# A second block whose composed weight and products use seven half-size products, in two passes over feature halves

### What is the reference?

```python
def _compose_weight(logits, A, B):        # A: (256, d_in, 64), B: (256, 64, d_out)
    vals, idx = jax.lax.top_k(logits, 32)
    w = jax.nn.softmax(vals)
    return jnp.einsum('k,kir,kro->io', w, A[idx], B[idx])
...
W1 = _compose_weight(fc1_logits, fc1_A, fc1_B)      # 1024 x 4096
W2 = _compose_weight(fc2_logits, fc2_A, fc2_B)      # 4096 x 1024, inner size 32 * 64 = 2048
h = jax.nn.gelu(jnp.einsum('bsd,df->bsf', x, W1))
return jnp.einsum('bsf,fd->bsd', h, W2)
...
x = x + _layernorm(_L0_attn_ref(_layernorm(x), ...))
x = x + _layernorm(_L0_ffn_ref(_layernorm(x), ...))
```

### Which lines change?

Each 2 x 2 block product C = A B of the second composition, of the up-product and of the down-product is formed from seven half-size products instead of eight. Sums of the operand blocks (`s1`, `s2`, `s4`, a difference in place, and likewise of B) are made ahead on VectorE in bf16, and the outputs are put together by one ScalarE copy and five VectorE additions in f32, three of the seven products being added up onto PSUM banks that others began. An up-job is a pair of feature tiles of 128 by 2 x 256 tokens (28 matmuls of 256 columns); a down-job is a pair of token tiles by 1024 outputs (56 matmuls of 512 columns), as is a composition job. Since the sums need room, the second block goes over the tokens twice, each time with half of the 4096 features: the first pass stores its partial output to DRAM, the second loads it and adds it on GpSimd, where the residual is added too. The gelu now comes in four instructions of 256 columns per job. Half of W2 is stored to DRAM and loaded for the second pass. The gathers of the composition are issued earlier, and begin in the last group of the stage before.

```diff
+    w2r = [arena(f"w2r{i}", 4096, BF16, 56 + 8 * i) for i in range(4)]
+    w2t = [arena(f"w2t{i}", 4096, BF16, 88 + 8 * i) for i in range(3)]
+    w1r = [arena(f"w1r{i}", 4096, BF16, 160 + 8 * i) for i in range(4)]
+    w1s = [arena(f"w1s{i}", 4096, BF16, (120, 136, 144)[i]) for i in range(3)]
+    gT = arena("gT", 4 * 2048, BF16, 0)
+    gT4 = gT.rearrange("p (t b m) -> p t b m", t=4, b=16)
+    pb = [arena(f"pb{i}", 2048, F32, 16 + 8 * i) for i in range(3)]
...
+    bX, bY, bZ = [psC[:, 0:512], psA[:, 0:512]], [psC[:, 512:1024], psA[:, 512:1024]], [psD, psE]
...
+    def job(G, k):
+        return 16 + 10 * G + k
+    def pair_tile(G, p, h):
+        return pb[(2 * G + p) % 3][:, h * 1024:(h + 1) * 1024]
+    def cells(J):
+        if J < 16:
+            o = [w2r[i][:, J * 512:(J + 1) * 512] if J < 8 else wst2[J % 2][:, i * 512:(i + 1) * 512] for i in range(1, 4)]
+            return cr[J % 2], cu[J % 2], cw[J % 2], o[0], o[1], o[2], 512
+        G, k = (J - 16) // 10, (J - 16) % 10
+        if k < 8:
+            return qr[J % 2], qu[J % 2], qw[J % 2], qu[J % 2], qr[J % 2], qw[J % 2], 256
+        a, b = pair_tile(G, k - 8, 0), pair_tile(G, k - 8, 1)
+        return b[:, 0:512], a[:, 512:1024], b[:, 512:1024], a[:, 512:1024], b[:, 0:512], b[:, 512:1024], 512
...
+            def add_pt(u):
+                J = job(8 + u // 4, 8 + u // 2 % 2)
+                e.wait_ge(s_pt[u % 2], 16 * (u // 2 + 1))
+                e.wait_ge(*s_c11.at(J + 1))
+                e.wait_ge(*s_c12.at(J + 1))
+                e.tensor_tensor(tile5(u), tile5(u), pt[u % 2], op=ALU.add).then_inc(*s_pa.up())
+            def add_x1(u):
+                e.wait_ge(s_yn5, u + 1)
+                e.wait_ge(s_x1r[u % 2], 16 * (u // 2 + 1))
+                e.tensor_tensor(tile5(u), tile5(u), x1r[u % 2], op=ALU.add).then_inc(s_out, 1)
+            def rstd5(u):
                 rstd1(mv2[u % 2], s_var5, u + 1, s_rs5)
+            for g in range(8):
+                if g >= 1:
+                    for u in (4 * g - 4, 4 * g - 3):
+                        rstd5(u)
+                        add_x1(u)
+                    rstd5(4 * g - 2)
+                add_pt(4 * g)
+                if g >= 1:
+                    add_x1(4 * g - 2)
+                add_pt(4 * g + 1)
+                if g >= 1:
+                    rstd5(4 * g - 1)
+                add_pt(4 * g + 2)
+                if g >= 1:
+                    add_x1(4 * g - 1)
+                add_pt(4 * g + 3)
+            for u in range(28, NT):
+                rstd5(u)
+                add_x1(u)
...
-            for g in range(NG):
-                e.wait_ge(s_xnT[g % 2], 16 * (g // 2 + 1))
-                for fb in range(32):
-                    j = g * 32 + fb
-                    if j >= 4:
-                        e.wait_ge(s_ge, j - 3)
-                    for c in range(8):
-                        o = (fb // 4) * 4096 + c * 512 + (fb % 4) * 128
-                        mm = e.matmul(fcb[j % 4], w1c_b[:, o:o + 128], xnT[g % 2][:, c * 512:(c + 1) * 512],
-                                      start=(c == 0), stop=(c == 7))
-                    mm.then_inc(s_f3, 1)
-                for i in range(4):
-                    u = 4 * g + i
-                    if u >= 2:
-                        e.wait_ge(s_yn5, u - 1)
-                    for fb in range(32):
-                        if i == 0:
-                            e.wait_ge(s_ge, 32 * g + fb + 1)
-                        for n in range(2):
-                            mm = e.matmul(psAB[u % 2][:, n * 512:(n + 1) * 512],
-                                          gT[:, fb * 512 + i * 128:fb * 512 + (i + 1) * 128],
-                                          w2c_b[:, fb * 1024 + n * 512:fb * 1024 + (n + 1) * 512],
-                                          start=(fb == 0), stop=(fb == 31))
-                    mm.then_inc(s_y, 1)
+            def prod(bank, n, lhs, rhs, first, done, last=None):
+                k = rhs.shape[-1] // n
+                for i in range(k):
+                    if last is not None and i == k - 1:
+                        e.wait_ge(*last)
+                    mm = e.matmul(bank[:, 0:n], lhs(i), rhs[:, i * n:(i + 1) * n], start=(first and i == 0),
+                                  stop=(i == k - 1), skip_group_check=not first)
+                mm.then_inc(*done.up())
...
+            def prod6(q):
+                if q >= 2:
+                    e.wait_ge(*s_c21.at(q - 1))
+                e.wait_ge(*s_tb.at(2))
+                e.wait_ge(*s_sa.at(4 * q + 2))
+                prod(bY[q % 2], 512, cols(sA[q % 2][1]), tb2, True, s_p6)
...
+            def prod4(q):
+                e.wait_ge(*s_tb.at(4))
+                e.wait_ge(*s_cw.at(q + 1))
+                prod(bY[q % 2], 512, raw(q, 1, 128), tb4, False, s_p4)
+            def prod3(q):
+                e.wait_ge(*s_sa.at(4 * q + 4))
+                e.wait_ge(*s_c22.at(q + 1))
+                prod(bZ[q % 2], 512, cols(sA[q % 2][2]), resw2[:, 12288:16384], False, s_p3)
...
+            for q in range(1, 16):
+                if q >= 2:
+                    prod1(q)
+                prod6(q)
+                prod4(q - 1)
+                prod5(q)
+                prod3(q - 1)
+                if q >= 2:
+                    prod2(q)
+                prod7(q)
+            def quad1(G, i):
+                J = job(G, i)
+                e.wait_ge(*s_c11.at(J - 1))
+                if i == 0:
+                    if G % 8 == 0:
+                        e.wait_ge(s_w1l, 128 * (G // 8 + 1))
+                    e.wait_ge(s_xnT, 32 * (G + 1))
+                prod(bX[J % 2], 256, wtile(w1r[0], i), xq[0], True, s_p1)
...
+            for G in range(16):
+                if G == 0:
+                    quad1(0, 0)
+                    quad6(0, 0)
+                    prod4(15)
+                    quad5(0, 0)
+                    prod3(15)
+                else:
+                    quad6(G, 0)
+                    quad5(G, 0)
+                    pair4(G - 1, 1)
+                    pair3(G - 1, 1)
+                quad2(G, 0)
+                quad7(G, 0)
+                for i in range(1, 8):
+                    quad1(G, i)
+                    quad6(G, i)
+                    quad4(G, i - 1)
+                    quad5(G, i)
+                    quad3(G, i - 1)
+                    quad2(G, i)
+                    quad7(G, i)
+                pair1(G, 0)
+                quad4(G, 7)
+                quad3(G, 7)
+                pair2(G, 0)
+                pair1(G, 1)
+                pair6(G, 0)
+                pair5(G, 0)
+                pair7(G, 0)
+                pair2(G, 1)
+                pair4(G, 0)
+                pair3(G, 0)
+                pair6(G, 1)
+                pair5(G, 1)
+                if G < 15:
+                    quad1(G + 1, 0)
+                pair7(G, 1)
...
+            def sum_b2():
+                b11, b21, b12, b22 = (resw2[:, i * 4096:(i + 1) * 4096] for i in range(4))
+                v.wait_ge(s_r2, 8)
+                v.wait_ge(s_f2, NT)
+                v.tensor_tensor(tb1, b12, b11, op=ALU.subtract).then_inc(*s_tb.up())
+                v.wait_ge(*s_tb.at(1))
+                v.tensor_tensor(tb2, b22, tb1, op=ALU.subtract).then_inc(*s_tb.up())
+                sum_a2(0)
+                v.tensor_tensor(b12, b22, b12, op=ALU.subtract).then_inc(*s_tb.up())
+                v.wait_ge(*s_tb.at(2))
+                v.tensor_tensor(tb4, b21, tb2, op=ALU.subtract).then_inc(*s_tb.up())
...
+            def add_u(J):
+                r, u, w, o12, o21, o22, n = cells(J)
+                v.wait_ge(*s_cr.at(J + 1))
+                v.wait_ge(*s_p6.at(J + 1))
+                v.tensor_tensor(u, r, bY[J % 2][:, 0:n], op=ALU.add).then_inc(*s_cu.up())
+            def add_w(J):
+                r, u, w, o12, o21, o22, n = cells(J)
+                v.wait_ge(*s_p7.at(J + 1))
+                v.tensor_tensor(w, r, bY[J % 2][:, 0:n], op=ALU.add).then_inc(*s_cw.up())
+            def add_22(J):
+                r, u, w, o12, o21, o22, n = cells(J)
+                v.wait_ge(*s_p5.at(J + 1))
+                v.wait_ge(*s_cw.at(J + 1))
...
+            def add_21(J):
+                r, u, w, o12, o21, o22, n = cells(J)
+                v.wait_ge(*s_p4.at(J + 1))
+                v.tensor_tensor(o21, r, bY[J % 2][:, 0:n], op=ALU.add).then_inc(*s_c21.up())
+            def add_12(J):
+                r, u, w, o12, o21, o22, n = cells(J)
+                v.wait_ge(*s_p3.at(J + 1))
+                v.wait_ge(*s_cu.at(J + 1))
+                v.tensor_tensor(o12, u, bZ[J % 2][:, 0:n], op=ALU.add).then_inc(*s_c12.up())
...
+            def sum_g(G, p):
+                n = 4 * (2 * G + p)
+                ta, tb = (gT[:, t * 2048:(t + 1) * 2048] for t in (2 * p, 2 * p + 1))
+                a11, a12, a21, a22 = ta[:, 0:1024], ta[:, 1024:2048], tb[:, 0:1024], tb[:, 1024:2048]
+                s1, s2, s4 = sG[p]
+                if p == 0:
```

(322 more changed lines are left out.)

305 lines of the change are left out of this document (206 added, 99 removed).

### Where does the old version spend its time?

How to read it: one execution, slowest core, us unless ns; L and a number is a source line. 1 busy time by engine, 2 the same in 40 slices (tenths; PEclk the granted TensorE clock), 3 DMA queues, 4 the chain that set the end, 5 groups by cost and what they waited for, 6 DMA issues and landing times.

```text
span 2502.2 us, 30492 instructions; the slowest of 8 cores (2475.8 to 2502.2 us)
## 1 busy us (share of the span) xinstructions
PE 2308.4 (92%) x10606; PEld 1049.8 (42%) x10820; DVE 916.2 (37%) x1546; ACT 769.6 (31%) x1027; POOL 362.7 (14%) x444
## 2 busy tenths in 40 slices
PE   2599999998399999999999699999999999999998
PEld 1234444443144444444444344444444444444443
DVE  6556666654456566656664000001001010100101
ACT  4343333322344344434443211222121312212130
POOL 1221112100113222322223111000000000000000
PEclk8777999999799999999999899999999999999999
DMA  7773566446954443444337844211112110111101
GB/s 192 184 207 93 123 126 131 114 114 180 239 135 136 131 123 111 142 131 118 89 119 235 219 73 90 57 34 51 51 34 68 34 68 24 61 43 42 50 18 51
DMA packets 166567, 265.33 MB, mean 106 GB/s; under 512 B 107665, under 2 KB 107665, under 8 KB 162321
## 3 DMA queue, kind: packets, MB, share of 16 engines
q1 hardware_dynamic: 147122, 198.35, 26.9%
q0 software_dynamic: 14688, 56.63, 12.2%
q10 hardware_dynamic: 4608, 8.39, 0.9%
HBM read 210.90 MB, written 67.11 MB: 111 GB/s over the span
## 4 chain that ended last, share of the span: by engine, by line
PE 85%; DMA 7%; DVE 3%; issue 2%; POOL 1%; ACT 1%; SPq 1%; DVEq 0%; POOLq 0%; ACTq 0%
PE psC L750 9%; PE psA L761 9%; PE psB L761 9%; PE psD L608 8%; PE psC L689 6%; PE psA L704 6%; PE psB L704 6%; PE psB L533 4%; PE psE L750 4%; PE psD L750 4%; PE psA L533 4%; PE psC L734 4%; PE psD L689 3%; PE psE L689 3%; PE psE L734 2%
## 5 line engine op out<-in xcount | busy, mean ns | idle before, releaser
L770 DVE BATCH_NORM_STATS2 st<-psA 128x6 f32<-128x512 f32 x16 | 11.2, 699 | 785.4 <-PE psA L761 785.4
L750 PE MATMUL psC<-xnT,w1c_b 128*128 128x512 bf16 x1004 | 230.1, 379 | 2.2 <-ACT w2c_b L1234 1.2
L761 PE MATMUL psA<-w2c_b,gT 128*128 128x512 bf16 x1004 | 222.4, 379 | 1.1
L761 PE MATMUL psB<-w2c_b,gT 128*128 128x512 bf16 x1003 | 222.4, 379 | 1.1
L608 PE MATMUL psD<-blk,resw 128*128 128x512 bf16 x869 | 218.1, 407 | 2.0 <-ACT wst L1115 0.8
L412 POOL TENSOR_TENSOR mva<-mva,powc 128x1 f32<-128x1 f32 x64 | 48.8, 762 | 1133.7 <-DVE mva L787 1133.7
L689 PE MATMUL psC<-h2T,w1a_b 128*128 128x512 bf16 x753 | 173.3, 381 | 4.3 <-DMA h2T<-h2row 3.6
L704 PE MATMUL psA<-w2a_b,mT 128*128 128x512 bf16 x752 | 168.0, 379 | 2.1 <-ACT mT L1218 0.7
L704 PE MATMUL psB<-w2a_b,mT 128*128 128x512 bf16 x752 | 167.5, 379 | 0.8
L1044 DVE SCALAR_TENSOR_TENSOR prel<-prel 128x512 f32<-128x512 f32 x192 | 134.0, 716 | 64.4 <-ACT prel L1213 64.2
L750 PEld LDWEIGHTS psC<-xnT,w1c_b 128*128 128x128 bf16 x1024 | 100.1, 98 | 122.2 <-issue 1.6
(11 more groups left out here) (178 smaller groups left out, 2768.1 us busy)
## 6 DMA issues: line engine op xcount, KB each, us to landing
xs<-x SPq DMA_DIRECT2D x32, 512.0 KB, 5.3
xb_scr<-xs SPq DMA_DIRECT2D x32, 512.0 KB, 3.7
xa<-xb_scr SPq DMA_DIRECT2D x32, 512.0 KB, 4.0
xr<-xb_scr SPq DMA_DIRECT2D x32, 512.0 KB, 4.6
xo<-x SPq DMA_DIRECT2D x32, 512.0 KB
x_scr<-x SPq DMA_DIRECT2D x32, 512.0 KB, 5.6
x1r<-x_scr SPq DMA_DIRECT2D x32, 512.0 KB, 4.2
out<-fo SPq DMA_DIRECT2D x32, 512.0 KB, 2.9
```

Source lines behind the costliest of these rows:

```text
L750: mm = e.matmul(fcb[j % 4], w1c_b[:, o:o + 128], xnT[g % 2][:, c * 512:(c + 1) * 512], start=(c == 0), stop=(c == 7))
L761: mm = e.matmul(psAB[u % 2][:, n * 512:(n + 1) * 512], gT[:, fb * 512 + i * 128:fb * 512 + (i + 1) * 128], w2c_b[:, fb * 1024 + n * 512:fb ...
L770: v.bn_stats(st[p][:, 0:6], src[:, 0:512]).then_inc(*dv.up())
```

### What were the times without the change?

| what | value |
|---|---|
| median of 3 runs | 2491.87 us |
| the profiled execution | 2503.77 us, span 2502.2 us |
| TensorE busy | 2308.4 us, 92% of the span |
| VectorE, ScalarE, GpSimd busy | 916.2, 769.6, 362.7 us |
| 1900 to 2502 us (second block): TensorE, VectorE, ScalarE busy | 588.84, 67.56, 123.92 us of 602 |
| granted clock from 1400 to 2490 us | 0.99 to 1.00 |

### What happened to the run time?

Slower: a run takes 0.72% more time than it did.

The changed kernel takes 2502.57 us (median of 12 runs) beside 2488.64 us before (12 runs, measured beside it): 1.0072 times the time, interval 1.0046 to 1.0097. In some executions of any of these kernels the cores of one die run at a lower granted clock and take some per cent longer; the ratios and comparisons here leave those out, which is why 1.0072 is not the quotient of the two medians. So it is slower by 0.7%, where 2410 us was forecast.

The account below looks back on a forecast made before the run. TensorE was taken to bound the kernel where the change acts; 2491.9 - 138 - 12 + 10 + 45 + 15 = 2412 us. It predicted 2410 us, range 2370 to 2465 us.

Parts of the forecast that it names:

- 640 of 5120 matmuls of 512 columns: Up-products and composition on TensorE: the seven-product form drops an eighth of the matmuls, worth 138 us, all on the path.
- The fear of exposed weight loads: Up-products 256 columns wide with a weight load each: a few ns exposed on 3584 matmuls, costing 10 us.
- the 45 us for TensorE's waits on VectorE: Matmuls wait for VectorE: 2 us per each of 16 groups, 0.1 us per each of 128 up-jobs, 45 us.
- The statistics: Second pass, eight of 0.70 us on VectorE: up to 39 us a group becomes 45 us, beside 48.3 us of TensorE.
- its 28 us of matmuls: Composition: 28 us less from dropped matmuls, within the 138 us for all 640.
- 12 us of a wait of 19.1 us inside it: Composition: the wait mostly goes with earlier gathers, though VectorE's first operand sums come in its place; 12 us won.
- The end was to grow by 15 us: After the last product, four tiles' partial sums and residuals queue on GpSimd at 2.39 us a tile: 15 us more.
- The strongest way to a slower kernel: VectorE's 45 us per group plus dependent waits bound it at some 60 us, ending near 2550 us; slower by over 1%: 0.06.

### Why was the prediction wrong?

**The main cause.** In the second pass GpSimd adds a stored partial output and a residual to each tile, and does so just when VectorE forms the bf16 sums of the next group's tokens. VectorE's operations on two SBUF tensors stood until GpSimd's additions ended: 2.84, 2.23 and 2.65 us instead of 0.68 us. TensorE, waiting for an output addition that comes behind them on VectorE, stood 4.1 us in each of six groups. A group of 512 tokens with half of the features mostly took 58.7 us instead of the 49.1 us of the first pass, where the kernel before needs 55.2 us. With GpSimd's additions merely moved behind those sums and all work kept, the group took 52.5 us and the kernel 2462 and 2464 us, instead of some 2500 us.

The Trainium skill has this rule in "SBUF — State Buffer", section "Who interferes with whom": an instruction of VectorE with two inputs in SBUF contends with a GpSimd instruction that reads SBUF, and the one that comes second stands still for the whole of the other. The trace agrees: each held-up sum ended 0.54 to 0.56 us after a GpSimd addition, and with one operand from PSUM VectorE took its usual 0.67 us inside a GpSimd addition.

**What was right.** 640 of 5120 matmuls of 512 columns were to go, 138 us at 0.215 us each. They went: in the first pass a group took 49.1 us, against 48.3 us for its 224 matmuls' worth. The fear of exposed weight loads was too large: four products of 256 columns follow each other in 0.437 us, 0.109 us each, so the 3584 narrow ones cost some 5 us over 1792 wide ones of 0.2155 us, not 10.

**The step that failed** is the 45 us for TensorE's waits on VectorE, spread evenly as 2 us for each of 16 groups and 0.1 us for each of 128 up-jobs. It took the cost of an operation from places in the trace where the other engine was quiet, and both passes as alike. For the second block, on the slowest core:

| term | us |
|---|---|
| 512 matmuls of 512 columns fewer | -110 |
| second pass above the first (7 intervals: 406.7 - 7 x 49.1) | +63 |
| turn between the passes (68.9 - 49.1) | +20 |
| first group, where VectorE also makes the sums of W2 | +6 |
| 16 groups, 49.1 us each instead of (883.8 - 110) / 16 = 48.34 us | +12 |
| last composition products, now inside this stretch | +3 |
| measured change on this core | -6 |

Against the 45 us stand 63 + 20 + 6 + 12 = 101 us in the second block alone, some 5 us of it the narrow products'. TensorE's recorded waits there add up to 62 us on VectorE and 5 us on a transfer, and with six of them its clock dropped for a moment (1.7 us lost in the one looked at below); the rest was not taken apart. The spread was wrong both ways: 2.8 us a group had been given to waits, where the first pass lost 0.8 us in all and a late group of the second 9.6 us more. Of the 63 us, 40 went when the GpSimd additions were moved (366.8 us for the same 7 intervals). The statistics, which the prediction counted as VectorE's extra load, have a smaller share: taken over 16 columns instead of 1024 they brought the 7 intervals from 407.4 to 390.6 us in the median of the cores (one run).

**Two smaller terms.** The composition was to win its 28 us of matmuls and 12 us of a wait of 19.1 us inside it; it won 8.6 us. New waits of 1.4 to 1.8 us in 14 of 16 jobs ate most of it, because VectorE made the next job's operand sums only after additions that wait for the last product. With the sums put first the composition took 211.4 us instead of 236.0 us, 33 us less than the 244.6 us before. And the 12 us were hardly won: on the slowest core waits of 8.8 us for ScalarE's first copies, 5.9 us for a gather and 3.1 us for the first sums stood in place of the 19.1 us. The end was to grow by 15 us and grew by 24.4 us. The last four tiles pass one after another through GpSimd, ScalarE and VectorE in the changed kernel's trace:

```profile
2476.86 1.24 ACT L1820 ACTIVATE pb<-pb,mva 128x1024 f32<-128x1024 f32 x1 [3.58 <-POOL mva L532]
2478.30 2.34 POOL L663 TENSOR_TENSOR pb<-pb,x1r 128x1024 f32<-128x1024 f32 x1 [1.54 <-ACT pb L1820]
2480.60 0.55 POOL L530 TENSOR_TENSOR mva<-mva,powc 128x1 f32<-128x1 f32 x1
2481.68 1.24 ACT L1820 ACTIVATE pb<-pb,mva 128x1024 f32<-128x1024 f32 x1 [3.58 <-POOL mva L532]
2483.13 2.34 POOL L663 TENSOR_TENSOR pb<-pb,x1r 128x1024 f32<-128x1024 f32 x1 [1.54 <-ACT pb L1820]
```

Each tile's normalization factor is made on GpSimd only after the residual of the tile before, so a tile costs 4.8 us, not the 2.39 us of one addition. That sum left out ScalarE and the factor, which stand in the same ring; this is read off the trace, and no run changed the order of the ring. Cutting GpSimd's additions to 8 columns brought the end from 35 to some 23 us, not to the 11 us of the kernel before.

The strongest way to a slower kernel had been named as VectorE's own load per group, at 2550 us. The direction was right and the mechanism wrong: VectorE is busy 243.06 of 340 us (71%) from 2100 to 2440 us, and part of that it stands still. Its own load did count, as said, but for some 17 us of the 63.

**What stays open.** The three stretches account for +7 us of a difference of some 14 us in the medians. They are medians of the eight cores, while the time is that of the slowest one, and the turn between the passes takes 60.2 to 70.5 us depending on the core; how much of the rest that makes was not isolated. No loss is seen ahead of the second composition: it starts at 1337.6 to 1350.8 us in the changed kernel and at 1339.0 to 1363.0 us in the kernel before. The turn between the passes (20 us on the slowest core) was only read off the trace: there TensorE waits 5.4 us for the transfer of W1's other half and later 8.4 us behind VectorE, which itself waits 7.2 us for W2's transfer. No run tested it.

### What carries over to other kernels?

A seven-product form trades matmuls for additions on the engine that was idle; price those additions at the moments when they run, not from rows where the other engines were quiet. Where VectorE combines two SBUF tensors on the critical path, keep GpSimd's tile work out of that stretch: one wait that postponed it was worth 38 us here. And in the order of an engine's work, put what needs no fresh product ahead of what waits for one.

### What did the runs show of the hardware?

bf16 sums of two SBUF tensors took 0.68 us for 1024 columns beside 1.226 us in f32, and 2.29 us for 4096. That is 0.52 ns for each further column, where f32 operands took 1.04 ns (1.226 us for 1024 columns, 3.359 us for 3072 with a bf16 output). The Trainium skill, "VectorE: DVE Perf Modes", section "Why `tensor_tensor` can't do 2×_2P or 4×" and the table of the section ahead of it, give this operation a doubled rate for bf16 and no higher one; the trace agrees (twice the rate for each further column, 1.8 times at 1024 columns with the fixed part).

The collision cost GpSimd too: its addition took 2.66 to 2.79 us while VectorE's operations crossed it, and 2.36 us with them out of the way.

A wait of 4.1 us cost TensorE more than itself. In windows of 5 us of the changed kernel (span, busy time of TensorE, weight loads, VectorE, ScalarE, GpSimd, granted clock, DMA share, GB/s):

```profile
2340.00:2345.00 5.00, 2.92 (x16) 1.42 (x16) 4.89 (x3) 0.00 (x0) 4.80 (x2) 1.00 0.74 220
2345.00:2350.00 5.00, 2.09 (x7) 0.81 (x8) 3.57 (x8) 0.00 (x0) 0.81 (x2) 0.84 0.74 195
2350.00:2355.00 5.00, 5.00 (x29) 2.91 (x28) 2.08 (x4) 1.26 (x2) 0.78 (x1) 0.82 0.01 5
```

The granted clock drops from its upper level, 2.4 GHz, to the lower, 1.2 GHz, for part of the last two of these stretches: TensorE had stood still from 2343.8 to 2347.9 us, and the drop is recorded from 2348.4 to 2351.8 us. The two products behind the wait take 3.10 and 2.40 us instead of 1.89 us: 1.7 us on top of 4.1. A like drop goes with each of the six waits of 4.1 us; with GpSimd's additions moved the waits are gone and the granted clock is 1.00 from 2060 to 2400 us.
